# Attention loop of a four-layer transformer kernel: scores and transposed scores issued apart, and PV of the unit three back

### What is the reference?

```python
def _L3_xattn_ref(query, key, value, qpos, kpos, Wq, bq, Wk, bk, Wv, bv, Wo, bo):   # x (32,128,128), ctx (32,120,128)
    q, k, v = (split_heads(a) for a in (query @ Wq + bq, key @ Wk + bk, value @ Wv + bv))   # 16 heads of 8
    attn = jnp.einsum('bhqd,bhkd->bhqk', q, k) * SCALE
    attn = jax.nn.softmax(attn, axis=-1)
    x = jnp.einsum('bhqk,bhkd->bhqd', attn, v)
    x = x.transpose(0, 2, 1, 3).reshape(B, Nq, C)
    return x @ Wo + bo
```

### Which lines change?

TensorE's loop is written anew. All scores of the next entry's half are issued first, then the transposed scores of the unit, then (in the first unit of an entry) the transpose of the maxima, then PV of the unit three back (it was two back), then the maxima's matmuls. The function `pair`, which mixed the two kinds of scores head by head, becomes three. VectorE takes the first two maxima of the next entry before it writes the maxima's correction `NMX` of this one, and its output step of the entry before the last comes after the first of its two last subtractions. The diff, cut to its core:

```diff
@@ VectorE @@
-                for b in range(NB):
-                    for i, j in enumerate(ORDER):
-                        n = NJ * b + i
+                def highest(b, r):
+                    for i in (2 * r, 2 * r + 1):
+                        j, n = ORDER[i], NJ * b + i
                         after("s1_ps", n + 1)
                         dve.tensor_reduce(MX[:, b, NK * j:NK * j + NK], bank(n % 2, 0, NK * S2)..., ALU.max, negate=True)...
+                highest(0, 0)
+                for b in range(NB):
+                    highest(b, 1)
                     after("mx", (NJ + 1) * b + NJ)
                     dve.tensor_reduce(MXR, ...).then_inc(sem["at_mx"], 1)
+                    if b + 1 < NB:
+                        highest(b + 1, 0)
                     after("nh", b + 1)
                     dve.scalar_tensor_tensor(NMX[:, b, :], ...).then_inc(sem["at_nm"], 1)
                     if b >= 2:
                         outputs(b - 2)
-                outputs(NB - 2)
                 for u in range(UNITS - LAST, UNITS):
                     after("exp", 2 * u + 2)
                     after("pv_ps", u - 2)
                     dve.tensor_tensor(ETL[u % 3][0:S2], ET[u % 2][0:S2], ETH[u % 3][0:S2], ALU.subtract)...
+                    if u == UNITS - LAST:
+                        outputs(NB - 2)
                 outputs(NB - 1)
@@ TensorE @@
-                def pair(b, r):
-                    ...
-                    for k in range(NK):
-                        for a, dst in enumerate(banks):
-                            mm(bank(dst, N * k, N * k + N, S2), ke[rows, k, ...], QE[rows, k, ...], ...)
-                        for i, j in enumerate(js):
-                            last = mm(bank(i, S2 * k, S2 * k + S2), QE[rows, k, ...], ke[rows, k, ...], ...)
-                    ...
+                def scores(b, r):
+                    js = ORDER[2 * r:2 * r + 2]
+                    if b or r:
+                        after("mx", (NJ + 1) * b + 2 * r - (r == 0))
+                    ...
+                def turned_scores(u):
+                    b, r = divmod(u, 2)
+                    if u >= 2:
+                        after("exp", 2 * (u - 2) + 2)
+                    ...
+                def less_maxima(u):
+                    if r == 0:
+                        after("nm", b + 1)
+                    ...
-                for b in range(NB + 1):
-                    for r in range(2):
-                        if b and r == 0:
-                            maxima(b - 1)
-                        pair(b, r)
-                        if b > 1:
-                            outputs(2 * (b - 2) + r)
-                for u in (UNITS - 2, UNITS - 1):
+                scores(0, 0)
+                scores(0, 1)
+                for u in range(UNITS):
+                    b, r = divmod(u, 2)
+                    if b + 1 < NB:
+                        scores(b + 1, r)
+                    turned_scores(u)
+                    if r == 0:
+                        maxima(b)
+                    if u >= 3:
+                        outputs(u - 3)
+                    less_maxima(u)
+                for u in range(UNITS - 3, UNITS):
                     outputs(u)
```

More of the change, by code:

```diff
@@ L1504, in maxima @@
                     pe.transpose(bank(6, 0, N), MXR.rearrange("p c h -> p (c h)"), IDN).then_inc(sem["at_mxt_ps"], 1)
-                def pair(b, r):
[L1508 to L1524, removed]
+                def scores(b, r):
+                    js = ORDER[2 * r:2 * r + 2]
+                    if b or r:
+                        after("mx", (NJ + 1) * b + 2 * r - (r == 0))
+                    if stage == "a2":
+                        for i in range(2):
+                            mm(bank(i, 0, NK * S2), IDB[:, :], MB2[:, :].unsqueeze(1).to_broadcast([128, NK, S2]),
+                               start=True, stop=False)
                     for k in range(NK):
-                        for a, dst in enumerate(banks):
-                            rows = slice(BLK * (2 * r + a), BLK * (2 * r + a) + BLK)
-                            mm(bank(dst, N * k, N * k + N, S2), ke[rows, k, S2 * (b - 1):S2 * b], QE[rows, k, N * (b - 1):N * b],
-                               start=(stage == "a3" and k == 0), stop=False)
                         for i, j in enumerate(js):
@@ L1535, in pair @@
                                 last.then_inc(sem["at_s1_ps"], 1)
-                    if banks:
-                        if r == 0:
-                            after("nm", b)
-                        for k in range(NK):
[L1540 to L1546, removed]
+                def turned_scores(u):
+                    b, r = divmod(u, 2)
+                    banks = [2 + 2 * (u % 2) + a for a in range(2)]
+                    if u >= 2:
+                        after("exp", 2 * (u - 2) + 2)
+                    if stage == "a2":
+                        for dst in banks:
+                            mm(bank(dst, 0, T, S2), MB2[:, :], IDB[:, :].unsqueeze(1).to_broadcast([128, NK, N]),
+                               start=True, stop=False)
+                    for k in range(NK):
+                        for a, dst in enumerate(banks):
+                            rows = slice(BLK * (2 * r + a), BLK * (2 * r + a) + BLK)
+                            mm(bank(dst, N * k, N * k + N, S2), ke[rows, k, S2 * b:S2 * b + S2], QE[rows, k, N * b:N * b + N],
+                               start=(stage == "a3" and k == 0), stop=False)
+                def less_maxima(u):
+                    b, r = divmod(u, 2)
+                    banks = [2 + 2 * (u % 2) + a for a in range(2)]
+                    if r == 0:
+                        after("nm", b + 1)
+                    for k in range(NK):
+                        for a, dst in enumerate(banks):
+                            j = 2 * r + a
+                            rows = slice(BLK * j, BLK * j + BLK)
+                            h = NK * j + k
+                            last = mm(bank(dst, N * k, N * k + N, S2), SELH[rows, h:h + 1].to_broadcast([BLK, S2]),
+                                      NMX[rows, b, :], start=False, stop=(k == NK - 1))
+                    last.then_inc(sem["at_s2_ps"], 1)
                 def outputs(u):
```

### Where does the old version spend its time?

One profiled execution on the slowest core, in us unless ns is written; L12 is line 12 of the kernel. 1 busy time (PEld: TensorE's weight loads), 2 busy tenths in 40 slices (PEclk: granted clock), 3 DMA queues, 4 the chain that ended last, 5 costly groups with the idle time before them and its releaser, 6 DMA issues.

```text
span 403.1 us, 5466 instructions; the slowest of 8 cores (398.7 to 403.1 us)
## 1 busy us (share of the span) xinstructions
PE 306.8 (76%) x2015; PEld 190.3 (47%) x2015; DVE 212.2 (53%) x489; ACT 194.0 (48%) x400; POOL 127.1 (32%) x130
## 2 busy tenths in 40 slices
PE   3779996597999935679738877899936586379994
PEld 3558474453344412245533663688832365233441
DVE  1697744456467772433445872333332663448982
ACT  1320316338678831054604968788812584105552
POOL 2424641340000002045211763454510281304552
PEclk9955598659899985655555999999985555559997
DMA  8970000150355500000000000000000000000000
GB/s 241 311 259 2 0 0 2 52 156 1 108 206 208 208 0 2 0 2 3 2 1 0 0 2 0 2 2 0 3 0 0 2 3 0 0 2 0 2 1 26
DMA packets 3361, 18.22 MB, mean 45 GB/s; under 512 B 639, under 2 KB 895, under 8 KB 1799
## 3 DMA queue, kind: packets, MB, share of 16 engines
q1 hardware_dynamic: 3335, 17.87, 13.3%
HBM read 17.61 MB, written 0.26 MB: 44 GB/s over the span
## 4 chain that ended last, share of the span: by engine, by line
PE 47%; DVE 23%; ACT 12%; issue 6%; DMA 6%; POOL 5%; POOLq 0%; SPq 0%; ACTq 0%; DVEq 0%
PE PS L1312 5%; DVE MA L1077 5%; PE PS L1314 4%; PE PS L1313 4%; DMA AA<-in_split 4%; PE PS L1307 4%; DVE AN L866 2%; POOL ARS L394 2%; PE PS L1626 2%; ACT MA L768 2%; PE PS L1523 2%; PE PS L1516 2%; PE PS L1738 2%; POOL MA L458 2%; DMA X<-in_x 2%
## 5 line engine op out<-in xcount | busy, mean ns | idle before, releaser
L394 POOL TENSOR_TENSOR ARS<-AVE,EXPO 128x4 f32<-128x4 f32 x8 | 8.2, 1020 | 117.3 <-DVE AVE L856 91.4
L488 POOL TENSOR_TENSOR MA<-MA 120x1024 f16<-120x1024 f32 x12 | 25.5, 2126 | 48.0 <-ACT MA L678 47.9
L1626 PE MATMUL PS<-MA,W 128*128 128x512 f32 x64 | 33.2, 608 | 0.0
L1077 DVE TENSOR_REDUCE MA<-PS 128x4 f32<-128x480 f32 x32 | 19.5, 651 | 18.4 <-PE PS L1532 18.4
L539 POOL TENSOR_TENSOR MA<-MA 128x512 f16<-128x512 f32 x16 | 18.5, 1157 | 27.9 <-ACT MA L824 27.9
L699 ACT ACTIVATE MA<-PS,B1P 128x512 f32<-128x512 f32 x32 | 21.9, 684 | 10.0 <-PE PS L1626 5.8
L550 ACT ACTIVATE MA<-PS 128x512 f32<-128x512 f32 (+3 forms) x29 | 14.6, 503 | 23.8 <-PE PS L1504 15.8
L550 ACT ACTIVATE ANT<-PS 128x512 f32<-128x512 f32 x9 | 5.4, 595 | 36.7 <-PE PS L1307 36.6
L672 ACT ACTIVATE MA<-PS 120x1024 f32<-120x1024 f32 x16 | 16.4, 1024 | 13.4 <-PE PS L1544 13.1
L1307 PE MATMUL PS<-EAR,AN 128*128 128x128 f32 x36 | 9.4, 413 | 16.6 <-DVE AN L866 15.2
L1196 DVE SCALAR_TENSOR_TENSOR MA<-PS,BUS,MA 128x256 f32<-128x256 f32 x16 | 7.7, 484 | 18.4 <-ACT MA L745 18.4
(11 more groups left out here) (364 smaller groups left out, 942.8 us busy)
## 6 DMA issues: line engine op xcount, KB each, us to landing
AA<-in_split SPq DMA_DIRECT2D x9, 1024.0 KB, 5.9
W<-in_w SPq DMA_DIRECT2D x2, 2048.0 KB, 18.3
MA<-in_mid SPq DMA_DIRECT2D x1, 1216.0 KB, 9.6
SELX<-in_select SPq DMA_DIRECT2D x1, 512.0 KB, 16.4
ROW<-in_rows SPq DMA_DIRECT2D x1, 449.0 KB, 6.8
EAR<-in_early SPq DMA_DIRECT2D x1, 384.0 KB, 5.4
X<-in_x SPq DMA_DIRECT2D x1, 256.0 KB, 6.2
LAT<-in_late SPq DMA_DIRECT2D x1, 256.0 KB, 16.1
```

Of the source, the lines that this page charges most:

```text
L488: pool.tensor_tensor(ETL[u % 3][0:S2], ET[u % 2][0:S2], ETH[u % 3][0:S2], ALU.subtract).then_inc(sem["at_etl"], 1)
L1077: dve.tensor_reduce(MX[:, b, NK * j:NK * j + NK], bank(n % 2, 0, NK * S2).rearrange("p (h k) -> p h k", h=NK), AX.X, ALU.max, negate=True) ...
L1626: mm(bank((4, 0)[(e - 1) % 2]), W2[:, e - 1, c, :], HID[:, c, :], start=(c == 0), stop=(c == 3)).then_inc(sem["m1_dn_ps"], 1)
```

### How long did it take before?

| | |
|---|---|
| time, median of 3 runs (lowest, highest) | 405.05 us (403.25, 405.4) |
| profiled execution, its own time | 404.93 us |
| its span, slowest core (all: 398.7 to 403.1) | 403.1 us |
| busy: TensorE, VectorE, ScalarE, GpSimd | 76%, 53%, 48%, 32% of the span |
| mean granted TensorE clock of the cores | 0.752 to 0.778 |
| attention of layer 2, of layer 3 (about) | 149 to 207 us, 298 to 344 us |

### What was expected?

TensorE was taken to set the pace in layer 2's attention: -2.0 + 2.8 + 0.7 - 0.4 = +1.1 us; layer 3's -0.8 us made +0.3 us, 405.3 us. Forecast 405.2 us, range 397.3 to 407.6.

### Did it help?

Run time went up by 0.98%.

The changed kernel takes 408.64 us (median of 4 runs, lowest 407.92), the kernel before 404.74 us over the runs on the same chip; the ratio is 1.0098, with a 95% interval of 1.0066 to 1.0129. That is slower by 1%, some 3.9 us. In one of the four runs (428.41 us) the cores of one die had a lower clock; the ratio leaves it out.

What follows compares the result with a forecast made beforehand.

Steps and rivals of the forecast that it cites:

- The maxima's correction: Layer 2's attention: the first subtraction of maxima comes after more work, charged once at +0.7 us.
- The idle time: Layer 2's attention: work between scores and their reductions removes TensorE's idle 0.66 us a batch, some 2 us over three batches.
- The two kinds of scores apart: Layer 2's attention: unmixed score matmuls cost another 0.47 us a unit, 2.8 us over six, about 0.1 us more for mask changes.
- The end of the stage and layer 3: Last subtractions no longer wait for unit 5's product, 0.4 us saved a stage; layer 3's attention estimated at -0.8 us.
- The slower rival: Both attention stages: separated groups cost full price, no idle time in the second absorbs them; about 407.8 us; slower: chance 0.22.
- The clock: Layer 2's attention: dense matmuls might raise TensorE to 2.4 GHz, giving 6 to 9 us, about 397.5 us; chance one in four.

### Why was the prediction wrong?

The forecast was 405.2 us (its sum gives 405.3), no measurable change; the kernel took 408.64 us against 404.74 us. The main cause is the place of the maxima's transpose behind the transposed scores. With that one call moved ahead of them and all the rest of the change kept, the kernel took 404.17 us, and layer 2's attention fell from 48.08 to 45.10 us (44.70 us before). With the late transpose put into the old order of TensorE, VectorE's new order with it, the kernel took 408.48 us; a part of that, up to 1.3 us in layer 2, can be VectorE's order. The late transpose is the largest single part and not the only one: two others, below, are worth 2.4 and 2.0 us in layer 2.

**The maxima's correction.** This step failed most. The prediction charged 0.7 us once, "the first subtraction of maxima comes after more work". The chain of transpose (TensorE), copy (ScalarE) and correction (VectorE) in fact stands on TensorE's path in every entry. From the transpose's start to the next matmul that needs it 1.2 us pass. In the first two entries nothing but a wait fills that (0.81 and 0.75 us idle); later PV fills most of it. Ahead of the transposed scores the same transpose costs 0.27 us, because the masks and transposed scores behind it, 1.46 us, cover the chain. The size was 2.98 us in place of 0.7 us. The reason given was not the right one either: in the changed kernel's layer 2 VectorE was idle for 1.1 us and more before each correction and began it as soon as the copy was done (copy 178.19 to 178.47, correction from 178.50). It was not its other work that made the correction late, but the place of the transpose on TensorE.

**The idle time.** It was to give 2 us over three batches, 0.66 us in each. The mechanism was right: the waits for the reduced maxima, 3.8 us in layer 2, went. The term was too small, as it took the middle entries for all; the first one, without PV, idled 2.13 us (0.91 and 1.22).

**The two kinds of scores apart.** The prediction charged 2.8 us, 0.47 us for each of six units, plus "about 0.1 us" for the extra changes. The timeline shows 0.51 us for the scores and 0.61 us for the transposed ones where the mixed sixteen took 0.47 us. That is 0.65 us a unit, 3.9 us: the mechanism was right, the size 1 us too low. With the two kinds set apart in the old kernel and nothing else changed, this cost and the idle time cancelled to within 0.05 us (layer 2 44.65 us, kernel 405.17 us). With the masks of both kinds issued ahead of both kinds of scores, the changed kernel took 404.91 us and its layer 2 45.68 us in place of 48.08 us. So either cure alone brings the kernel back to the time of before. No run has both, and their gains, 2.4 and 2.98 us of a loss of 3.38 us, need not add up. What marks the transpose as the main cause is that its cure gives back more, and that the kinds apart alone cost nothing.

**PV between.** This step was missing; the prediction has no price for PV's new place. Put between the transposed scores and the maxima's matmuls, it splits a stretch of 32-row matmuls and adds 0.25 us a unit. With the transpose of the maxima ahead of the transposed scores and PV behind the maxima's matmuls the kernel took 403.09 us, layer 2's attention 43.08 us.

With the sizes now measured, the prediction's sum for layer 2 reads -3.8 (idle time) +3.9 (apart) +3.0 (transpose) +1.25 (PV between) -0.4 (end of the stage) = +3.95 us; the stage lost 3.4 us. The parts are not independent of each other, and no run separates the 0.5 us between.

**The end of the stage and layer 3.** These came out. From the start of the last exponential to the residual add 8.18 us passed before and 7.72 us after in layer 3, and 8.11 and 7.72 us in layer 2 (core 0), the 0.4 us of the estimate. The estimate for layer 3 was -0.8 us, the measured mean -0.9 us, and with the change in layer 3 alone the kernel took 403.7 us. The prediction gave no sum for the -0.8 us, and where the other half of the gain comes from was not separated, so that this figure fits is in part luck.

**The slower rival.** Slower by over 0.5% was given 0.22. It had the right side but a wrong reason: it asked for a full price of the separated groups in layer 3, and there they cost nothing that shows (with the two kinds apart and nothing else changed, layer 3 took 31.8 us against 32.2 us before, at an equal clock). It ended at 407.8 us.

**The clock.** One chance in four was given to a rise to 2.4 GHz. It did not come: the granted clock is 0.50 over layer 2's attention on all eight cores of the changed kernel, with TensorE busy 43.9 of 54 us on core 0.

What stays open: at an equal clock layer 2 lost 3.4 us and layer 3 gained 1.0 us (32.15 to 31.12), which makes 2.4 us of the 3.9 us. The means of the cores make 2.9 us, as three cores of the profiled execution of before had the higher clock for a while. The time is that of the slowest core: on it the two stages took 76.07 us before and 79.18 us after, and all else 327.0 and 327.7 us, where the other cores have 322 to 327 us; so 3.1 us of this core's 3.8 us lie in the stages. The early transpose gave back 3.2 us in the two stages and 4.5 us in the kernel's time, and where the difference lies is not known.

### What carries over to other kernels?

When a loop is reordered on an engine that is nearly always busy, set the idle time that a new order removes against the busy time that it adds; write both sums for the first, the middle and the last pass, since they differ: here one pass idled 2.13 us and the next 0.66 us. A small operation that starts a round trip over other engines belongs as early as its input allows, with independent work behind it and not ahead of it: here its place was worth 1% of the kernel. Small matmuls on different rows of the array should stand next to each other, with no whole-array matmul between them: here the masks between them cost 2.4 us of a stage of 48.1 us. And look at what the next engine of the round trip has queued ahead of its part: two reductions ahead of the correction held it up in two of the runs in layer 2, and not in the changed kernel.

### What did the runs show of the hardware?

**Matmuls on different rows of the array run together across a stretch of eight.** In layer 3 of the changed kernel the program issues eight scores and then eight transposed scores. TensorE's timeline has their starts interleaved (slowest core):

```profile
320.21 0.28 PE L1523 MATMUL PS<-KE,MA 32*128 32x120 f16 x2 [1.31 <-DVE MA L1077]
320.24 0.36 PE L1541 MATMUL PS<-MA,KE 32*120 32x128 f16 x2
320.29 0.40 PE L1523 MATMUL PS<-KE,MA 32*128 32x120 f16 x4
320.39 0.32 PE L1541 MATMUL PS<-MA,KE 32*120 32x128 f16 x2
320.49 0.30 PE L1523 MATMUL PS<-KE,MA 32*128 32x120 f16 x2
320.50 0.42 PE L1541 MATMUL PS<-MA,KE 32*120 32x128 f16 x4
320.85 0.47 PE L1509 MATMUL PS<-EAR,MA 128*128 128x128 f32 x1
```

The sixteen take 0.64 us (320.21 to 320.85) where a transpose on the whole array follows, while the same sixteen with masks between them took 0.51 and 0.61 us. Where another 32-row matmul follows they take 0.50 us (321.59 to 322.09 in layer 3 of the old kernel with the two kinds apart, core 4), against 0.47 us when they alternate in the program. So they hardly have to alternate; what ended the overlap in these runs was a matmul on all rows in between. The Trainium skill, "TensorE: Matmul & The Clock Gate", section "The mechanism" of its part on packing small matmuls, says that matmuls start and end strictly in program order. These recorded starts do not agree, and the measurement decides.

**A busy TensorE did not get its higher clock.** In the changed kernel with the maxima's transpose ahead of the transposed scores the engine counts as busy for all of 18.5 us, and is granted 0.50 (busy time by window, core 4):

```profile
178.00:184.00 6.00, 6.00 (x64) 3.25 (x63) 2.03 (x4) 2.72 (x4) 3.27 (x2) 0.50 0.00 0
184.00:196.50 12.50, 12.50 (x171) 7.69 (x169) 4.12 (x12) 7.07 (x9) 6.37 (x3) 0.50 0.01 3
```

On core 1 of the kernel before, less busy and in the same loop, the clock was up for a while:

```profile
178.00:184.00 6.00, 5.08 (x104) 3.65 (x95) 3.15 (x7) 3.69 (x5) 3.70 (x2) 0.78 0.01 3
```

That core's stage took 42.57 us, against 44.70 us on the cores at 1.2 GHz throughout. The Trainium skill, "TensorE: Matmul & The Clock Gate", section "Part 1: The HAM clock gate", says that activity releases the throttle. By the profile's busy time these two cores do not agree with that, and no run shows what made the one core rise.
